# First attention of a language-model tower on one Trainium2 core: which operand of the probability-value matmul is stationary, where the softmax division is done, and what follows from both

## The chip, the core and the metric

The kernel runs on one core of a Trainium2 chip. A core has five engines that run side by side, each with its own instruction queue: TensorE (PE, the matrix engine; its weight loads are listed as PEld), VectorE (DVE), ScalarE (ACT), GpSimd (POOL) and SyncE (SP). They wait for one another through semaphores. TensorE writes its results to PSUM, a small memory of eight banks per partition; the others read them from there. The clock of TensorE is granted by the chip and has two levels, 1.2 and 2.4 GHz, which the profile shows as 0.5 and 1.0. The metric is the time of one execution in microseconds (us). Changes within 0.2% (about 4 us) can't be told from no change here.

## The reference

2048 tokens of width 512 go through an embedding lookup, a first attention block with a feed-forward part, a mixture of 16 experts, a second attention, and a mixture of 8 experts. Only the first attention is touched by the change. It has 16 heads of 32 columns, which all share one key and one value head of 32 columns, and works on sequences of 128 tokens:

```python
q = (h @ wq + bq).reshape(B, S, N_HEADS, HEAD_DIM)
kv = h @ wkv + bkv
k, v = (kv[..., :KV_DIM], kv[..., KV_DIM:])
scores = jnp.einsum('bshd,btd->bhst', q, k) * scale
scores = jnp.where(causal, scores, jnp.finfo(scores.dtype).min)
probs = jax.nn.softmax(scores, axis=-1)
attn = jnp.einsum('bhst,btd->bshd', probs, v).reshape(B, S, H)
x = attn @ wo + bo + res
```

## The kernel before

Everything is in fp32. For large products each operand is cut in a part and a rest of type fp32r, and three products of them are added (`PASSES`); the products inside the first attention (scores, turning, weighing of the values) are plain fp32, and the trace shows each such matmul as two records.

The stage `attention_first` takes the 2048 tokens as 16 tiles of 128, in four groups of four tiles. A group g runs so:

- DVE normalises the next group's tiles (`normalise`), while PE projects the present one: `project(g)` makes the four 128-row chunks of the turned queries and the turned keys (60 fp32r matmuls, line 502), ACT empties each from PSUM into `qT` and `kT` (line 445), and 16 fp32 matmuls make the values (line 508). The value columns are held four times side by side (`QUADS`), 128 in place of 32.
- Then come eight units u, two per tile, each of eight heads of one tile. PE makes a unit's scores (`scores`, lines 520 and 523): twice a bf16 matmul that writes the causal mask into a PSUM bank, and behind it four matmuls with 32 contracted rows. DVE takes the row maximum (`shift`, lines 364 and 366), ACT the exponential (`exponent`, line 450), DVE the sum, its reciprocal and the division of all 1024 columns (`divide`, lines 372 to 376). PE turns the divided probabilities (`turn_probs`, line 532), ACT copies them to `probT` (line 469), and PE weighs the values (`weigh`, line 547): the values are stationary, and the turned probabilities of four heads move, 512 columns, twice. The result has heads on its partitions already. Of each 128 partitions only 32 are used: ACT copies them to `oT` (line 459) and DVE takes the rest (line 358), each twice per unit.
- Once a tile has its two units, PE makes its output (`output`, line 554, 12 fp32r matmuls), and DVE adds it to the residual (`residual`, line 381).

All orders are written out by hand. On PE, unit u is: turn the probabilities of u, scores of u+3, output of the tile before (u = 2, 4, 6), weigh u. After the first two units' scores PE turns the normalised tiles of the next group (line 487), which ACT empties between its first two exponentials, and PE waits for the last of these before the third unit's scores. PSUM has four banks for two units of scores, two for turned probabilities (and turned tiles), and two, `ps_m[0]` and `ps_m[1]`, which the projections, the weighing and the output share; so a weighing into `ps_m[1]` waits until `residual` has read an output from there (semaphore `x1_done`), and every unit's weighing until `rest_of_heads` has read the one before (`o_rest`).

The three groups 0 to 2 run in a loop on PE and ACT, groups 1 and 2 on DVE.

Of the kernel before, what the change touches and what calls it, by code (L numbers as in the profile page):

```python
# [15 lines left out]
P = 128  # L16
D = 512
# [192 lines left out]
PASSES = ((0, 0), (0, 1), (1, 0))  # L210


def attention_first(k, d):
# [27 lines left out]
    vals = k.sb("vals", [P, GT, QUADS * HD])  # L241
# [3 lines left out]
    rsum = k.sb("rsum", [P, AHEAD, UH, 1])  # L245
# [16 lines left out]
    s_ready, shifted, exp_done, prob_ready = (k.sem(n) for n in ("s_ready", "shifted", "exp_done", "prob_ready"))  # L262
    pt_ready, pt_done = k.sem("pt_ready"), k.sem("pt_done")
    pv_ready, o_done, o_rest = k.sem("pv_ready"), k.sem("o_done"), k.sem("o_rest")
# [4 lines left out]
    with k.nc.Block() as block:  # L269
# [45 lines left out]
        def _(v):  # L315
            v.sem_inc(x1_done, FIRST)
            v.sem_inc(o_rest, FIRST)
# [36 lines left out]
            def rest_of_heads(g, u):  # L354
                for r in range(2):
                    q = slice(HD * (2 * (u % 2) + r), HD * (2 * (u % 2) + r + 1))
                    v.wait_ge(o_done, 2 * (g * UNITS + u) + (r + 1))
                    v.tensor_tensor(oT[1][q, :, :], ps_m[r][q, :].rearrange("p (c n) -> p c n", c=KC), oT[0][q, :, :],
                                    ALU.subtract).then_inc(o_rest, 1)

            def shift(g, u):

                v.wait_ge(s_ready, g * UNITS + (u + 1))
# [5 lines left out]
            def divide(g, u):  # L369

                v.wait_ge(exp_done, g * UNITS + (u + 1))
                steps.note(v.tensor_reduce(rsum[:, u % AHEAD, :, 0], prob[:, u % AHEAD, :, :], AX.X, ALU.add))
                steps.settle()
                steps.note(v.reciprocal(rsum[:, u % AHEAD, :, :], rsum[:, u % AHEAD, :, :]))
                steps.settle()
# [3 lines left out]
            def residual(g, b):  # L379
                v.wait_ge(wo_ready, g * GT + (b + 1))  # L380
                v.tensor_tensor(tile(x, g, b), ps_m[1][:, :], tile(x, g, b), ALU.add).then_inc(x1_done, 1)

            def group(g, last):
                if not last:
                    normalise(g + 1, False)
                else:
                    v.wait_ge(t_ready, GROUPS * KC)
                    v.wait_ge(x1_done, FIRST + GT)
                    normalise_ahead(v, steps, ahead, k, x)
                v.wait_ge(v_mm, g + 1)  # L390
                v.tensor_tensor(vals[:, :, :], ps_m[1][:, :].rearrange("p (t n) -> p t n", t=GT),
                                bv_rows[:, :].rearrange("p (t n) -> p t n", t=1).to_broadcast([P, GT, QUADS * HD]),
# [4 lines left out]
                divide(g, 0)  # L397
# [11 lines left out]
                residual(g, GT - 1)  # L409
# [12 lines left out]
            with steps.loop(GROUPS - 2, 4 * GT + 1 + 3 * UNITS) as i:  # L422
                group(i + 1, False)
            group(GROUPS - 1, True)

        @block.scalar
        def _(act):
# [13 lines left out]
            def group(g, last):  # L441
                for c in range(KC + 1):
                    act.wait_ge(qk_mm, g * (KC + 1) + (c + 1))
                    out, bias = (qT[:, c, :], bq[:, c:c + 1]) if c < KC else (kT[:, :], bk4[:, :])
                    act.activation(out, ps_m[c % 2][:, :], ACT.Identity, bias=bias).then_inc(qk_done, 1)

                def exponent(u):
                    act.wait_ge(shifted, g * UNITS + (u + 1))
# [5 lines left out]
                def heads(u):  # L454

                    for r in range(2):
# [2162 lines left out]
```

## Time and profile before

| | us |
|---|---|
| median of three runs | 2160.23 (2158.46 to 2160.46) |
| the profiled execution | 2158.95 |
| its span | 2157.1 |
| PE busy over the span | 1845.6 (86%) |
| DVE, ACT, POOL busy | 1068.3, 629.0, 570.0 |
| first attention, from the first projection to the last residual | 43.03 to 420.60 |

A profile lists records of instructions with start, duration and the tiles they write and read ("out<-in"; for a matmul the moving operand stands first behind the arrow, the stationary one second). A stretch of idle time is put down to what ended it. Matmul records overlap: what one costs in a row of them is the distance of their starts, not their length.

### The profile page before, as it was taken

To read this page: it belongs to the slowest core of one execution; us is meant where nothing else is said; L and a number is where in the kernel's file an instruction comes from. 1 tells how busy PE (TensorE), PEld (TensorE's weight loads), DVE (VectorE), ACT (ScalarE), POOL (GpSimd) and SP (SyncE) were. 2 spreads that over 40 slices of the span, in tenths; PEclk is the share of its full clock that TensorE was granted. 3 is DMA by queue.
4 is the path that set the end of the run, shared out by engine and by line. 5 is a ranking of instruction groups with operands and counts; after the bars stand their busy time and mean duration, and the time that the engine had idled before them with its cause. 6 is when DMAs were issued, how large, how long until landed. Compare 5 with 4: busy or idle time off the path is not lost. (4 is left out here: it accounts for less than half of the span.)

```text
span 2157.1 us, 28104 instructions
## 1 busy us (share of the span) xinstructions
PE 1845.6 (86%) x9288; PEld 1507.2 (70%) x9288; DVE 1068.3 (50%) x1932; ACT 629.0 (29%) x1215; POOL 570.0 (26%) x557
## 2 busy tenths in 40 slices
PE   2998899768999997998979999999994799747991
PEld 2666666447888884676769999999994677626880
DVE  5676574574444446344223333333333787574554
ACT  2435443442222323311112222222222333332331
POOL 5400100043000000004735554644203620003542
PEclk9798988979999998999989999999997899868995
DMA  4200000190100003104664454554323520334446
GB/s 133 79 0 0 0 0 1 42 389 37 40 20 19 0 0 122 59 1 138 233 195 150 149 162 155 168 155 127 120 74 107 163 72 0 117 117 155 136 131 253
DMA packets 91500, 216.86 MB, mean 101 GB/s; under 512 B 12416, under 2 KB 15872, under 8 KB 90112
## 3 DMA queue, kind: packets, MB, share of 16 engines
q1 hardware_dynamic: 49600, 111.57, 15.1%
q0 software_dynamic: 19040, 62.41, 8.9%
q10 hardware_dynamic: 22752, 41.43, 6.3%
q8 instruction: 70, 1.15, 0.2%
q14 instruction: 38, 0.31, 0.0%
HBM read 134.36 MB, written 81.00 MB: 100 GB/s over the span
## 5 line engine op out<-in xcount | busy, mean ns | idle before, releaser
L1755 PE MATMUL m0e_ps_u<-m0e_up,m0e_rowsT 128*128 x632 | 212.6, 336 | 3.3 <-DVE m0e_rowsT_rest L1694 3.0
L1755 PE MATMUL m0e_ps_u<-m0e_up_rest,m0e_rowsT 128*128 x632 | 204.4, 323 | 0.0
L1755 PE MATMUL m0e_ps_u<-m0e_up,m0e_rowsT_rest 128*128 x632 | 203.5, 322 | 0.0
L1701 DVE TENSOR_TENSOR m0e_hid<-m0e_ps_u,m0e_act_up 128x352 f32<-128x352 f32 x79 | 41.4, 524 | 239.8 <-ACT m0e_act_up L1652 239.8
L725 DVE TENSOR_TENSOR h<-ps_p,h 128x512 f32<-128x512 f32 x128 | 88.5, 691 | 105.0 <-PE ps_p L836 103.0
L140 POOL TENSOR_TENSOR norm_rstd<-norm_var_eps,minus_half 128x4 f32<-128x4 f32 x21 | 21.4, 1021 | 394.2 <-DVE norm_var_eps L104 270.6
L1755 PEld LDWEIGHTS m0e_ps_u<-m0e_up,m0e_rowsT 128*128 128x128 f32 x632 | 119.2, 189 | 7.3 <-issue 4.2
L1755 PEld LDWEIGHTS m0e_ps_u<-m0e_up,m0e_rowsT_rest 128*128 128x128 f32 x632 | 119.8, 190 | 0.0
L1755 PEld LDWEIGHTS m0e_ps_u<-m0e_up_rest,m0e_rowsT 128*128 128x128 f32 x632 | 119.3, 189 | 0.0
L1652 ACT ACTIVATE m0e_act_up<-m0e_ps_u 128x352 f32<-128x352 f32 x79 | 36.7, 465 | 263.7 <-PE m0e_ps_u L1755 263.7
L823 PE MATMUL ps_f<-ff_aT,ff_part 128*128 128x512 f32 x256 | 102.1, 399 | 13.1 <-DVE ff_aT_rest L706 8.2
L787 ACT ACTIVATE ps_f<-ps_f,ff_bias 128x512 f32<-128x512 f32 x64 | 42.4, 662 | 238.2 <-PE ps_f L823 238.1
L1623 POOL TENSOR_TENSOR m0e_up_rest<-m0e_raw,m0e_up 128x704 fp32r<-128x704 f32 x60 | 102.3, 1705 | 4.8
L1863 POOL DMA_INDIRECT a_came<-m_result,m_slot x64 | 66.5, 1039 | 136.1 <-POOLq L171 117.2
L823 PE MATMUL ps_f<-ff_aT_rest,ff_part 128*128 128x512 f32 x256 | 101.7, 397 | 0.0
L823 PE MATMUL ps_f<-ff_aT,ff_part_rest 128*128 128x512 f32 x256 | 101.3, 396 | 0.0
L836 PE MATMUL ps_p<-ff_part,gT 128*128 128x512 f32 x256 | 100.9, 394 | 0.0
L836 PE MATMUL ps_p<-ff_part_rest,gT 128*128 128x512 f32 x256 | 100.3, 392 | 0.0
L836 PE MATMUL ps_p<-ff_part,gT_rest 128*128 128x512 f32 x256 | 100.0, 391 | 0.0
L1621 POOL CAST m0e_up<-m0e_raw 128x704 fp32r<-128x704 f32 x60 | 46.3, 772 | 201.6 <-DMA m0e_raw<-in_m_up 201.6
L1259 POOL DMA_INDIRECT m_sorted<-x,m_slot x64 | 62.3, 974 | 138.2 <-DVE m_slot L1071 119.0
L1713 DVE COPY m0e_y<-m0e_ps_d 128x512 f32<-128x512 f32 x79 | 54.6, 691 | 84.4 <-PE m0e_ps_d L1777 84.4
(363 smaller groups left out, 4761.5 us busy)
## 6 DMA issues: line engine op xcount, KB each, us to landing
m0e_raw<-in_m_up SPq DMA_DIRECT2D x64, 352.0 KB, 5.6
m0e_rows<-m_sorted ACTq DMA_DIRECT2D x79, 256.0 KB, 3.0
m_result<-m0e_y ACTq DMA_DIRECT2D x79, 256.0 KB, 3.2
m_sorted<-ff_zeros SPq DMA_DIRECT2D x9, 2048.0 KB, 18.4
m0e_raw<-in_m_down SPq DMA_DIRECT2D x48, 256.0 KB, 2.7
ff_raw<-in_ff SPq DMA_DIRECT2D x8, 1024.0 KB, 6.0
m_rows<-a SPq DMA_DIRECT2D x8, 1024.0 KB, 5.6
m_y<-m_result SPq DMA_DIRECT2D x16, 512.0 KB, 10.7
```

Of the source, the lines that this page charges most:

```text
L725: v.tensor_tensor(t, ps_p[j % 2][:, :], t, ALU.add).then_inc(h_done, 1)
L787: act.activation(f, f, ACT.Gelu_apprx_tanh, bias=bias[m // GROUPS % 2][:, c:c + 1])\
L823: mm = pe.matmul(ps_f[m % 2][c][:, :], fc_weights(q, w, a_, c), aT[t][:, a_, g * GN:(g + 1) * GN], start=(a_ == 0 and p == 0), stop=(a_ == ...
L836: mm = pe.matmul(ps_p[j % 2][:, :], gT[m % 2][t][:, c, j * P:(j + 1) * P], proj_weights(q, w, c), start=(c == 0 and p == 0), stop=(c == SC ...
L1259: pool.indirect_dma_start(r.sorted, bass.IndirectOffsetOnAxis(ap=r.slot[:, t, c:c + 1].bitcast(U32), axis=0), fetched[t % BACK0], None)\
L1621: pool.tensor_copy(part, came).then_inc(cut, 1)
L1623: pool.tensor_tensor(rest, came, part, ALU.subtract).then_inc(split, 1)
L1652: act.activation(act_up[b % 2][:, :], ps_u[b % 2][:, 0, 0:MID0], ACT.Silu).then_inc(acted, 1)
L1701: v.tensor_tensor(hid[b % 2][:, 0:MID0], ps_u[b % 2][:, 1, 0:MID0], act_up[b % 2][:, :], ALU.mult)\
L1713: v.tensor_copy(y[b % 2][:, :], ps_d[b % 2][:, :]).then_inc(y_ready, 1)
L1755: mm = pe.matmul(ps_u[b % 2][:, side, 0:MID0], rowsT[b % 2][x][:, c, :], up[w][:, bass.ds(i, 1), c, side * MID0:(side + 1) * MID0] .rearra ...
L1863: pool.indirect_dma_start(came[t % CAME2][:, c, :], None, r.result, bass.IndirectOffsetOnAxis(ap=r.slot[:, t, c:c + 1].bitcast(U32), axis= ...
```

## The change

The stage `attention_first` is written anew in these points:

- **Weighing.** The turned probabilities of one head (128 by 128) become the stationary operand and the 32 value columns the moving one: eight fp32 matmuls with 32 moving columns per unit in place of two with 512. The result of a tile has tokens on its partitions and all 512 head columns in one bank, `ps_m[0]`. `vals` and the values' projection are 32 columns wide in place of 128.
- **Division.** The probabilities are turned undivided: `turn_probs` waits for the exponential (`exp_done`) and no longer for the division. DVE takes sums and reciprocals per unit (`weights_sum`), and divides once per tile, 512 columns, from `ps_m[0]` into a new tile `o` (`divide`).
- **Turned heads.** PE turns `o` by four transposes per tile into `ps_m[1]` (`turn_heads`); ACT copies it whole to `oT` (`cut_heads`), DVE takes the rest (`rest_of_heads`), each once per tile.
- **Order.** The output of a tile comes one unit later (u = 3, 5, 7) and the turning of its heads at u = 2, 4, 6. Of the last tile of a group both come behind the units, with the first chunk of the next group's projection between them. The chunks of the projection use the two banks as 0, 0, 1, 0, 1 (`BANKS`).
- **Scores.** Both mask matmuls of a unit stand first, and then the eight 32-row matmuls, in turn from one strip of 32 rows and the other, into two banks.
- **Loops.** The groups are written out on PE, ACT and DVE; there are no loops in the stage any more.

```diff
+BANKS = (0, 0, 1, 0, 1)
...
-    vals = k.sb("vals", [P, GT, QUADS * HD])
+    vals = k.sb("vals", [P, GT, HD])
+    o = k.sb("o", [P, 2, D])
...
-            def divide(g, u):
-                v.wait_ge(exp_done, g * UNITS + (u + 1))
-                steps.note(v.tensor_reduce(rsum[:, u % AHEAD, :, 0], prob[:, u % AHEAD, :, :], AX.X, ALU.add))
...
-                v.tensor_tensor(prob[:, u % AHEAD, :, :], prob[:, u % AHEAD, :, :],
-                                rsum[:, u % AHEAD, :, :].to_broadcast([P, UH, P]), ALU.mult).then_inc(prob_ready, 1)
+            def weights_sum(g, u):
+                n = g * UNITS + u
+                at = rsum[:, n // 2 % 2, n % 2 * UH:(n % 2 + 1) * UH, :]
+                v.wait_ge(exp_done, n + 1)
+                steps.note(v.tensor_reduce(at[:, :, 0], prob[:, u % AHEAD, :, :], AX.X, ALU.add))
+                steps.settle(summed)
+                steps.note(v.reciprocal(at, at))
+            def divide(t):
+                v.wait_ge(pv_ready, 2 * t + 2)
+                if t >= 2:
+                    v.wait_ge(ot_ready, t - 1)
+                steps.settle()
+                heads = lambda buf: buf.rearrange("p (m q n) -> p m q n", m=KC, q=QUADS)
+                v.tensor_tensor(heads(o[:, t % 2, :]), heads(ps_m[0][:, :]),
+                                rsum[:, t % 2, :, :].rearrange("p (q m) n -> p m q n", m=KC)
+                                .to_broadcast([P, KC, QUADS, HD]), ALU.mult).then_inc(o_made, 1)
...
                 for u in range(UNITS):
+                    t = g * GT + u // 2
                     if u + 1 < UNITS:
-                        divide(g, u + 1)
+                        weights_sum(g, u + 1)
                     if u + AHEAD < UNITS:
                         shift(g, u + AHEAD)
                     if u % 2 == 0 and u >= 2:
-                        residual(g, u // 2 - 1)
-                    rest_of_heads(g, u)
+                        rest_of_heads(t - 1)
+                    if u % 2 == 1 and u >= 3:
+                        residual(t - 1)
+                    if u % 2 == 1:
+                        divide(t)
...
                 def exponent(u):
-                    act.wait_ge(shifted, g * UNITS + (u + 1))
+                    n = g * UNITS + u
+                    act.wait_ge(shifted, n + 1)
+                    if n >= AHEAD:
+                        act.wait_ge(pt_ready, n - AHEAD + 1)
+                        act.wait_ge(summed, n - AHEAD + 1)
...
-                def heads(u):
-                    for r in range(2):
-                        q = slice(HD * (2 * (u % 2) + r), HD * (2 * (u % 2) + r + 1))
-                        act.wait_ge(pv_ready, 2 * (g * UNITS + u) + (r + 1))
-                        act.copy(oT[0][q, :, :], ps_m[r][q, :].rearrange("p (c n) -> p c n", c=KC)).then_inc(o_done, 1)
+                def cut_heads(t):
+                    act.wait_ge(ot_ready, t + 1)
+                    if t >= 1:
+                        act.wait_ge(wo_ready, t)
+                    act.copy(oT[0][:, :, :], ps_m[1][:, :].rearrange("p (c n) -> p c n", c=KC)).then_inc(ot_cut, 1)
...
                 for r in range(2):
-                    q = 2 * (u % 2) + r
-                    bank = ps_s[:, u % 2, 4 * r:4 * r + 4, :]
-                    pe.matmul(bank, k.ident16[:, :], mask[:, :].rearrange("p (h n) -> p h n", h=4),
-                              start=True, stop=False)
-                    for m in range(KC):
-                        last = pe.matmul(bank[:, m, :], qT[HD * q:HD * (q + 1), m, b * P:(b + 1) * P],
+                    pe.matmul(ps_s[:, u % 2, 4 * r:4 * r + 4, :], k.ident16[:, :],
+                              mask[:, :].rearrange("p (h n) -> p h n", h=4), start=True, stop=False)
+                for m in range(KC):
+                    for r in range(2):
+                        q = 2 * (u % 2) + r
+                        last = pe.matmul(ps_s[:, u % 2, 4 * r + m, :], qT[HD * q:HD * (q + 1), m, b * P:(b + 1) * P],
                                          kT[HD * q:HD * (q + 1), b * P:(b + 1) * P], start=False, stop=(m == KC - 1))
...
             def weigh(g, u):
-                pe.wait_ge(pt_done, g * UNITS + (u + 1))
+                t = g * GT + u // 2
+                pe.wait_ge(pt_done, g * UNITS + u + 1)
                 if u == 0:
-                    pe.wait_ge(qk_done, (g + 1) * (KC + 1))
                     pe.wait_ge(v_done, g + 1)
+                elif u % 2 == 0:
+                    pe.wait_ge(o_made, t)
+                for i in range(UH):
+                    m, q = i % KC, 2 * (u % 2) + i // KC
+                    at = (m * QUADS + q) * HD
+                    last = pe.matmul(ps_m[0][:, at:at + HD], probT[:, u % 2, i, :], vals[:, u // 2, :],
+                                     start=True, stop=True)
+                last.then_inc(pv_ready, 1)
+            def turn_heads(t):
+                pe.wait_ge(o_made, t + 1)
...
                 for c in range(KC):
+                    last = pe.transpose(ps_m[1][:, c * P:(c + 1) * P], o[:, t % 2, c * P:(c + 1) * P], k.ident[:, :])
+                last.then_inc(ot_ready, 1)
...
                     if u % 2 == 0 and u >= 2:
-                        output(g, u // 2 - 1)
+                        turn_heads(t - 1)
+                    if u % 2 == 1 and u >= 3:
+                        output(t - 1)
                     weigh(g, u)
-                output(g, GT - 1)
+                turn_heads(g * GT + GT - 1)
+                if not last:
+                    project(g + 1, (0,))
+                output(g * GT + GT - 1)
```

On PE, unit 2 of group 0 reads so before (`ps_m` receives the weighing and the output, `ps_s` the scores, `ps_t` the turned probabilities):

```order
L532 MATMUL ps_t<-ident,prob 128x128 x8
L520 MATMUL ps_s<-mask,ident 128x512
L523 MATMUL ps_s<-kT,qT 128x128 x4
L520 MATMUL ps_s<-mask,ident 128x512
L523 MATMUL ps_s<-kT,qT 128x128 x4
L554 MATMUL ps_m<-wo_part,oT_part 128x512
...
L547 MATMUL ps_m<-probT,vals 128x512
L546 REGISTER_ALU
L547 MATMUL ps_m<-probT,vals 128x512
```

and so in the change, up to the start of the output in unit 3:

```order
L556 MATMUL ps_t<-ident,prob 128x128 x8
L540 MATMUL ps_s<-mask,ident 128x512 x2
L545 MATMUL ps_s<-kT,qT 128x128 x8
L580 MATMUL ps_m<-ident,o 128x128 x4
L569 MATMUL ps_m<-vals,probT 128x32 x8
L556 MATMUL ps_t<-ident,prob 128x128 x8
L540 MATMUL ps_s<-mask,ident 128x512 x2
L545 MATMUL ps_s<-kT,qT 128x128 x8
L587 MATMUL ps_m<-wo_part,oT_part 128x512
```

The output has moved behind the next unit's scores, four transposes of `o` stand where it was, one mask no longer parts the two halves of the scores, and the weighing is eight matmuls with 32 moving columns.

On DVE, the same unit before (unit 2 of a group: sum, reciprocal and division of unit 3, maximum of unit 5, residual of the first tile, rests of unit 2):

```order
L372 TENSOR_REDUCE rsum<-prob 128x8
L374 RECIPROCAL rsum<-rsum 128x8
L376 TENSOR_TENSOR prob<-prob,rsum 128x1024
L364 TENSOR_REDUCE top<-ps_s 128x8
L366 TENSOR_SCALAR top<-top 128x8
L381 TENSOR_TENSOR x<-ps_m,x 128x512
L358 TENSOR_TENSOR oT_rest<-ps_m,oT_part 32x512
```

and units 2 and 3 in the change:

```order
L373 TENSOR_REDUCE rsum<-prob 128x8
L375 RECIPROCAL rsum<-rsum 128x8
L363 TENSOR_REDUCE top<-ps_s 128x8
L365 TENSOR_SCALAR top<-top 128x8
L357 TENSOR_TENSOR oT_rest<-ps_m,oT_part 128x512
L389 TENSOR_TENSOR x<-ps_m,x 128x512
L383 TENSOR_TENSOR o<-ps_m,rsum 128x512
```

The division of 1024 columns per unit is gone; one of 512 columns per tile stands at the end of every second unit, where it waits for that unit's weighing.

## Rows read from the trace of the kernel before

**Rows 1.** Busy time per engine in groups 1 and 3; PEclk is the granted clock.

```profile
core 0: us, PE busy (x) PEld busy (x) DVE busy (x) ACT busy (x) POOL busy (x), PEclk, DMA share, GB/s
141.07:236.98 95.91, 84.08 (x398) 60.04 (x396) 64.05 (x99) 42.62 (x101) 6.99 (x6) 0.89 0.00 0
332.60:420.60 88.00, 81.61 (x381) 58.03 (x379) 52.14 (x75) 37.55 (x93) 1.02 (x1) 0.90 0.00 1
```

**Rows 2.** Timeline of PE, a unit of group 1 at full clock (start, length, idle before).

```profile
191.64 1.98 PE L547 MATMUL ps_m<-probT,vals 128*128 128x512 f32 x4
193.46 1.04 PE L532 MATMUL ps_t<-ident,prob 128*128 128x128 f32 x8
194.33 0.38 PE L520 MATMUL ps_s<-mask,ident 128*128 128x512 bf16 x1
194.64 1.15 PE L523 MATMUL ps_s<-kT,qT 32*128 32x128 f32 x8
...
197.13 0.50 PE L554 MATMUL ps_m<-wo_part,oT_part 128*128 128x512 f32 x1
...
199.98 1.02 PE L547 MATMUL ps_m<-probT,vals 128*128 128x512 f32 x2
```

**Rows 3.** Timeline of PE, the idle times inside group 1.

```profile
202.38 1.12 PE L547 MATMUL ps_m<-probT,vals 128*128 128x512 f32 x2 [1.38 <-DVE x L381]
...
219.60 1.98 PE L547 MATMUL ps_m<-probT,vals 128*128 128x512 f32 x4 [1.18 <-ACT probT L469]
...
223.65 0.50 PE L554 MATMUL ps_m<-wo_part,oT_part 128*128 128x512 f32 x1 [0.88 <-DVE oT_rest L358]
...
234.13 0.50 PE L554 MATMUL ps_m<-wo_part,oT_part 128*128 128x512 f32 x1 [1.40 <-DVE oT_rest L358]
```

**Rows 4.** Timeline of PE, fp32 matmuls with few moving columns, group 0 and last routing.

```profile
59.35 3.73 PE L508 MATMUL ps_m<-wv,aT 128*128 128x128 f32 x32
62.92 0.38 PE L520 MATMUL ps_s<-mask,ident 128*128 128x512 bf16 x1
...
1878.94 1.84 PE L2267 MATMUL m_ps_q<-wg,m_tanhT 8*128 8x8 f32 x8 [2.91 <-ACT m_tanhT L2242]
```

**Rows 5.** Timeline of PE, the head of group 1, partly at half clock.

```profile
158.24 0.38 PE L520 MATMUL ps_s<-mask,ident 128*128 128x512 bf16 x1
...
171.88 0.61 PE L520 MATMUL ps_s<-mask,ident 128*128 128x512 bf16 x1 [4.14 <-ACT aT L436]
...
183.83 3.78 PE L547 MATMUL ps_m<-probT,vals 128*128 128x512 f32 x4
187.40 1.60 PE L532 MATMUL ps_t<-ident,prob 128*128 128x128 f32 x8
```

**Rows 6.** Busy time in stretches of one granted clock each (columns as in Rows 1).

```profile
62.92:69.07 6.15, 6.15 (x43) 4.68 (x41) 3.48 (x7) 1.70 (x7) 4.63 (x6) 1.00 0.51 168
168.07:188.53 20.46, 16.65 (x54) 11.65 (x55) 6.29 (x9) 8.50 (x22) 0.00 (x0) 0.50 0.00 0
188.55:260.21 71.66, 65.46 (x332) 47.12 (x331) 48.80 (x79) 30.66 (x73) 6.97 (x6) 1.00 0.00 0
260.23:263.62 3.39, 3.09 (x14) 2.13 (x12) 3.29 (x5) 3.33 (x8) 0.00 (x0) 0.50 0.00 0
263.64:267.04 3.40, 0.17 (x2) 0.00 (x0) 0.27 (x1) 3.37 (x10) 0.00 (x0) 1.00 0.00 0
267.54:284.10 16.56, 16.56 (x53) 11.56 (x54) 6.21 (x9) 4.75 (x12) 0.00 (x0) 0.50 0.00 0
356.47:372.85 16.38, 16.38 (x53) 11.38 (x53) 9.01 (x14) 6.41 (x19) 0.00 (x0) 0.50 0.01 2
```

**Rows 7.** Timeline of PE, turning of the tiles in group 2.

```profile
259.76 2.77 PE L487 MATMUL ps_t<-ident,a 128*128 128x128 f32 x12
```

**Rows 8.** Lines of ACT and DVE, first 420 us (busy us, mean ns | idle before).

```profile
L469 ACT COPY probT<-ps_t 128x1024 f32<-128x1024 f32 x32 | 32.4, 1012 | 33.3 <-PE ps_t L532 33.1
L381 DVE TENSOR_TENSOR x<-ps_m,x 128x512 f32 x8 | 5.5, 692 | 9.5 <-PE ps_m L554 9.4
```

More of the change, by code:

```diff
@@ L421, in _ @@
                 replace(g)
-            with steps.loop(GROUPS - 2, 4 * GT + 1 + 3 * UNITS) as i:
-                group(i + 1, False)
-            group(GROUPS - 1, True)
+            for g in range(1, GROUPS):
+                group(g, g == GROUPS - 1)
         @block.scalar
@@ L471, in group @@
                         exponent(u + 2)
-                    heads(u)
+                    if u % 2 == 0 and u >= 2:
+                        cut_heads(g * GT + u // 2 - 1)
+                cut_heads(g * GT + GT - 1)
             turn(0, range(KC))
-            with act.Fori(0, GROUPS - 1) as g:
-                group(g, False)
-            group(GROUPS - 1, True)
+            for g in range(GROUPS):
+                group(g, g == GROUPS - 1)
         @block.tensor
@@ L489, in turn, with project @@
                     last.then_inc(t_ready, 1)
-            def project(g):
-                pe.wait_ge(aT_rest, (g + 1) * KC)
-                pe.wait_ge(o_rest, FIRST + g * 2 * UNITS)
-                for c in range(KC + 1):
-                    if c == 1:
-                        pe.wait_ge(x1_done, FIRST + g * GT)
-                    if c >= 2:
-                        pe.wait_ge(qk_done, g * (KC + 1) + (c - 1))
+            def project(g, some):
+                done = g * (KC + 1)
+                for c in some:
+                    if c == 0:
+                        pe.wait_ge(aT_rest, (g + 1) * KC)
+                        if g >= 1:
+                            pe.wait_ge(o_made, g * GT)
+                    elif c == 2:
+                        if g >= 1:
+                            pe.wait_ge(x1_done, g * GT)
+                    else:
+                        pe.wait_ge(qk_done, done + (c if c == 1 else c - 1))
                     for i in range(KC):
@@ L535, in weigh, with output @@
             def weigh(g, u):
-                pe.wait_ge(pt_done, g * UNITS + (u + 1))
+                t = g * GT + u // 2
+                pe.wait_ge(pt_done, g * UNITS + u + 1)
                 if u == 0:
-                    pe.wait_ge(qk_done, (g + 1) * (KC + 1))
                     pe.wait_ge(v_done, g + 1)
-                else:
-                    pe.wait_ge(o_rest, FIRST + 2 * (g * UNITS + u))
-                for r in range(2):
-                    if r == 1 and u % 2 == 0 and u >= 2:
-                        pe.wait_ge(x1_done, FIRST + g * GT + u // 2)
-                    pe.matmul(ps_m[r][:, :].rearrange("p (h n) -> p h n", h=4), vals[:, u // 2, :],
-                              probT[:, u % 2, 4 * r:4 * r + 4, :], start=True, stop=True).then_inc(pv_ready, 1)
-            def output(g, b):
-                pe.wait_ge(o_rest, FIRST + 2 * (g * UNITS + 2 * (b + 1)))
-                for c in range(KC):
-                    for n, (t, w) in enumerate(PASSES):
-                        last = pe.matmul(ps_m[1][:, :], oT[t][:, c, :], wo_parts[w][:, c, :],
+                elif u % 2 == 0:
[8 more added lines that the diff above has]
+                pe.wait_ge(o_made, t + 1)
+                if t % GT == 0:
+                    pe.wait_ge(qk_done, (t // GT + 1) * (KC + 1))
+                else:
+                    pe.wait_ge(x1_done, t)
+                for c in range(KC):
+                    last = pe.transpose(ps_m[1][:, c * P:(c + 1) * P], o[:, t % 2, c * P:(c + 1) * P], k.ident[:, :])
+                last.then_inc(ot_ready, 1)
+            def output(t):
+                pe.wait_ge(ot_rest, t + 1)
+                for c in range(KC):
+                    for n, (part, w) in enumerate(PASSES):
+                        last = pe.matmul(ps_m[1][:, :], oT[part][:, c, :], wo_parts[w][:, c, :],
                                          start=(c == 0 and n == 0), stop=(c == KC - 1 and n == len(PASSES) - 1))
@@ L558, in group @@
             def group(g, last):
-                project(g)
+                if g == 0:
+                    project(g, (0,))
+                project(g, (1, 2, 3, 4))
+                project_values(g)
                 pe.wait_ge(qk_done, (g + 1) * (KC + 1))
@@ L579, in _ @@
             pe.wait_ge(cut_rest, len(cut_weights))
-            with pe.Fori(0, GROUPS - 1) as g:
-                group(g, False)
-            group(GROUPS - 1, True)
+            for g in range(GROUPS):
+                group(g, g == GROUPS - 1)
 def feed_forward(k, d):
```

64 lines of the change are left out of this document (32 added, 32 removed).

## Prediction

> **What bounds the kernel now.** I read the busy time by group first, then the timeline of PE inside a group, then stretches of one granted clock.
>
> The first attention is bound by PE. In group 1 PE is busy for 84.08 of 95.91 us, DVE for 64.05, ACT for 42.62 [rows 1]. So what DVE and ACT lose gains only where PE waits for them, and the change is priced by PE's work, PE's waits and PE's clock.
>
> A unit at full clock is back to back on PE [rows 2]: weighing 1.82 us (191.64 to 193.46), turning 0.87 (0.109 per transpose), scores 2.80 (194.33 to 197.13), an output 2.85 (197.13 to 199.98). Of the scores, 0.31 is from a mask to the first 32-row record, so a half is 0.31 + 1.09. PE idles in group 1 for 1.38, 0.88 and 1.40 us and twice 1.18 [rows 3], 6.0 in all: for the residual that must read the shared bank, for `probT`, and for the rests of the heads.
>
> The head of a group is different. From the first scores at 158.24 to the third unit's scores at 171.88 it is ACT that sets the pace, with exponentials and the next group's turned tiles in turn; PE's last wait there is 4.14 us [rows 5]. Behind it PE works at half clock (0.50, the level of 1.2 GHz): 16.65 us of busy time in group 1, 16.56 and 16.38 in groups 2 and 3 [rows 6]; group 0 is alike. Each such us could be half a us, so some 33 us of the stage lie in these four stretches.
>
> **The change, part by part.** Times are differences against the profiled execution.
>
> 1. *Weighing.* Two matmuls with 512 moving columns become eight with 32, each with a stationary operand of 128 columns to load; as each is two records, 4 records per unit become 16. What does a record with few moving columns cost? With 128 columns 32 records take 3.57 us (59.35 to 62.92), 0.112 each; with 8 columns eight take 1.84 us at half clock, 0.23 each and so at most 0.115 at full clock [rows 4]. The columns went down 16 times and the price not at all: the load sets it. A unit is 16 x 0.112 = 1.79 us for 1.82, over 32 units **-1 us**. If loads were free it would be a quarter, 0.45, and 43 us less; both rows stand against that. The values' projection keeps its 32 records per group and its price: 0.
>
> 2. *Masks together.* One change between mask and 32-row matmuls goes. A mask of 512 columns costs like a record of the output, 2.85 / 12 = 0.24; the scores become 0.24 + 0.31 + 1.09 + 8 x 0.112 = 2.54 us, 0.26 less. It counts 29 times: in groups 0 to 2 the first two units lie before the wait for ACT, and only the first one shortens that chain. **-8 us**.
>
> 3. *Strips in turn.* Neighbouring 32-row records now use different rows of the array and different banks. No row of before shows two such neighbours. One end: they run one after the other, as neighbours of the same strip do, 0. The other: two for the price of one, 8 x 0.112 = 0.90 us per unit, 29 times, -26. I take **-26**. The nearest row is that of the 32-row matmuls: 8 of them in 1.09 us though each brings a load [rows 2], so a load and a stream overlap there on the same strip already; on two strips there is less to share. The Trainium skill ("TensorEngine Tiling (Array Packing)", Key Properties) says that different tiles of the array execute loads and matmuls in parallel. By that rule the term is -26 too; no run here shows it yet.
>
> 4. *Turned heads.* 64 transposes at 0.109: **+7 us**.
>
> 5. *Waits.* The 6.0 us per group go: the output's bank is no longer the weighing's, and the rests are taken one unit ahead of their use. New ones: `turn_heads` at u = 6 waits for the division, 0.1 + 0.69 us [rows 8] less the 0.87 of turning, 0; the weighing of unit 6 waits for `probT`, 1.01 us [rows 8] and 0.2 to start, less the 0.44 of turned heads, 0.8; behind unit 7 the division is bare, 0.9. So -4.3 per group, **-17 us**. The wait from turned heads to rests (copy and subtraction, some 1.6) is hidden by the first projection chunk, 12 x 0.23 = 2.7; without that cover it would be 4 x 1.6. The waiting `divide` holds the next unit's sum and maximum back on DVE, but these scores come 0.87 + 1.7 us later anyway, and the division takes 0.9. In group 0 the second chunk waits for the first's bank, **+1**.
>
> 6. *DVE, ACT, loops.* The division of 1024 columns, 48 casts and 48 rests go, hidden by PE in every unit: 0. SP and POOL keep their rows. Written-out loops: 0, since PE shows no gap where a group begins.
>
> So far -1 - 8 - 26 + 7 - 17 + 1 = -44 us.
>
> 7. *The clock.* In group 1 PE starts its third scores at 171.88 and is never idle, yet the clock stays at 0.50 until 188.53, 1.1 us after the first weighing with its 512-column records (183.83 to 187.40) [rows 5, 6]. Scores and one turning alone, 12 us of them, hadn't raised it. In each group it had fallen behind the two units of scores in a row: in group 0 PE was busy throughout at 1.00 from 62.92 to 69.07 and then at half clock, in groups 1 and 2 it stands at 0.50 from 168.07 and 260.23 on [rows 6]. Other work can raise it: at 263.63, in the middle of 16 transposes on end, it rose without any wide record [rows 6, 7]. So the change takes away the work that raised it. The next wide records behind the third scores are those of `output` in unit 3. Bounds: nothing is lost if the turning, which now meets two masks on end, raises it as early as before; if it rises only halfway through that output, the work at half clock is 5 scores of 1.64, 4 turnings, 3 weighings, 0.44 and 1.4, together 18.9 us of full-clock work, costing 18.9 more where before 8.3 were lost: 10.6 per group, 42 in all. The nearest row is that of the transposes at 259.76: turning and masks on end are like them, records with all 128 rows and 128 or more moving columns, but fewer of them. So I take the middle, **+22 us**.
>
> **Forecast**: -44 + 22 = -22 us, 2137 for the profiled execution; the median lies 1.3 higher: 2138.
>
> **Rivals.**
>
> *A. The strips don't run side by side, and the clock stays low: slower.* Term 3 is 0, so -18. Scores are then 2.54 us, mostly of narrow work (32 rows, or 32 moving columns in the weighing), and nothing before the output raises the clock: 5 x 2.54 + 3.5 + 5.4 + 0.44 + 1.4 = 23.4 us at half clock, 15.1 more per group, +60. Between two outputs stand two weighings, two scores and 0.44 us of turned heads; like the two units of scores in a row at 62.92 that can make it fall again, for some 5 us per group, +20. Sum +62: 2222. It decides where PE works at 0.50 from the third scores to unit 3. For it: the raise behind the weighing in all four groups. Against: the raise at 263.63.
>
> *B. Strips one after the other, clock as before*: -18, 2142.
>
> *C. Strips side by side, clock as before*: -44, 2116. For B and C: the clock held from 188.55 to 260.21 through scores, weighings and outputs [rows 6]. The Trainium skill ("TensorE: Matmul & The Clock Gate", Part 1) has the clock follow how busy the PE has been; by that rule PE, which stays busy, keeps its clock, and the time is that of B or C. The trace agrees only in part: 16 us of unbroken work stood at 0.50.
>
> *D. Loads are cheap*, against term 1: 43 less, some 2095.
>
> **How the numbers follow.** Side by side or not is near even; that narrow records don't lift the clock is more likely than not, some 0.7. Forecast 0.38, with its own range from 2110 (clock near as before) to 2165 (clock low to the first output, with a fall behind it), of which 0.32 is faster, 0.03 the same, 0.03 slower. A 0.33, B 0.13, C 0.13, D 0.03. What a measurement tells from no change is 0.2%, 4 us. Faster 0.32 + 0.13 + 0.13 + 0.03 = 0.61, same 0.03, slower 0.36. The range 2105 to 2225 leaves out D, the lower part of C and the upper part of A, some 0.17.
>
> **What would show it.** The weighing's records stand 0.112 apart at full clock (term 1; 0.03 would be D). The 16 score records of a unit take 0.9 us and not 1.8 (term 3). PE's idle time in groups 1 and 2 falls by 4 us each. The clock rises before the first output of each group and holds to the next group's head; a rise only in unit 3, and falls between outputs, is A. The forecast is wrong if scores keep 2.5 us, or if the granted clock of the groups, 0.89 before, falls below 0.8.

## The result, and the profile after

| | before | change |
|---|---|---|
| median of the runs, us | 2160.35 | 2111.74 |
| their spread | 2158.46 to 2160.94 | 2108.59 to 2113.36 |
| the profiled execution, its span | 2158.95, 2157.1 | 2111.62, 2109.8 |
| first attention, first projection to last residual | 377.57 | 332.59 |
| PE in it: busy, idle | 339.06, 38.51 | 306.26, 26.33 |
| PE busy at a granted clock of 0.50 in it | 72.52 | 81.50 |

The change takes 0.9776 of the time before (95% interval 0.9761 to 0.9792), 48.6 us less, where 22 less were forecast. Of the 47.3 us by which the spans differ, 45.0 lie in the first attention.

Busy time in the changed kernel: groups 1 and 3, then the whole stage. Groups are cut at the second chunk of the projection here, since the first now stands ahead of the output before it.

```profile
131.34:216.84 85.50, 78.80 (x510) 65.75 (x508) 49.27 (x83) 35.42 (x89) 7.00 (x6) 0.82 0.00 1
...
299.18:375.34 76.16, 70.48 (x481) 59.19 (x479) 36.03 (x59) 29.55 (x80) 1.02 (x1) 0.89 0.00 1
...
42.75:375.34 332.59, 306.26 (x2016) 255.88 (x2016) 175.97 (x295) 136.60 (x348) 42.91 (x40) 0.86 0.05 15
```

Against [rows 1], group 1 went from 95.91 to 85.50 us (its own first chunk is out, that of group 2 is in) and group 3 from 88.00 to 76.16 (its first chunk is out and none is in, so some 3 us of this are the cut). DVE fell from 64.05 to 49.27 in group 1, which by itself gains nothing, since PE is still the bound.

Timeline of PE, a unit at full clock:

```profile
95.68 0.65 PE L580 MATMUL ps_m<-ident,o 128*128 128x128 f32 x4
96.17 1.87 PE L569 MATMUL ps_m<-vals,probT 128*128 128x32 f32 x16
97.88 1.07 PE L556 MATMUL ps_t<-ident,prob 128*128 128x128 f32 x8
98.78 0.59 PE L540 MATMUL ps_s<-mask,ident 128*128 128x512 bf16 x2
99.31 1.16 PE L545 MATMUL ps_s<-kT,qT 32*128 32x128 f32 x16
100.40 0.50 PE L587 MATMUL ps_m<-wo_part,oT_part 128*128 128x512 f32 x1
```

Beside [rows 2]: scores from 98.78 to 100.40 take 1.62 us, not 2.80; weighing 1.71 (96.17 to 97.88), not 1.82; turned heads 0.49 per tile. Taken singly, the 16 score records stand in pairs: the first two start at 99.310 and 99.317, the next pair 0.21 later, and then one pair every 0.112. The weighing's records, too, stand 0.112 apart.

Timeline of PE, what is left of the waits in group 1, and the last output of group 3:

```profile
161.74 1.03 PE L540 MATMUL ps_s<-mask,ident 128*128 128x512 bf16 x2 [3.60 <-ACT aT L448]
...
164.72 1.97 PE L556 MATMUL ps_t<-ident,prob 128*128 128x128 f32 x8
...
202.71 1.97 PE L569 MATMUL ps_m<-vals,probT 128*128 128x32 f32 x16 [0.57 <-ACT probT L484]
...
210.85 0.66 PE L580 MATMUL ps_m<-ident,o 128*128 128x128 f32 x4 [0.78 <-DVE o L383]
...
370.00 0.50 PE L587 MATMUL ps_m<-wo_part,oT_part 128*128 128x512 f32 x1 [1.40 <-DVE oT_rest L357]
```

The waits of [rows 3] are gone; 0.57 for `probT` and 0.78 for the division are new, as forecast (0.8 and 0.9). The output at 370.00 has no projection chunk ahead of it and waits 1.40, which the forecast had left out; those of groups 0 to 2, which have one, don't wait. The head still waits for ACT (3.60), and its third unit's scores, at half clock, take 2.98 us (161.74 to 164.72).

All stretches at 0.50 in the stage, the last line their sum (PE: its busy time in them):

```profile
63.23:90.53 27.30, 23.47 (x124) 17.91 (x126) 11.70 (x17) 13.83 (x36) 19.09 (x19) 0.50 0.47 154
145.15:175.87 30.72, 25.37 (x131) 18.96 (x132) 15.45 (x27) 13.47 (x35) 5.96 (x5) 0.50 0.00 1
237.31:250.96 13.65, 8.78 (x44) 6.02 (x46) 4.14 (x6) 9.14 (x22) 0.00 (x0) 0.50 0.00 0
257.79:261.20 3.41, 3.41 (x18) 2.51 (x19) 3.26 (x6) 1.50 (x4) 0.00 (x0) 0.50 0.00 0
291.92:295.33 3.41, 3.41 (x11) 2.73 (x10) 0.69 (x1) 0.59 (x1) 0.00 (x0) 0.50 0.00 0
319.23:332.88 13.65, 13.65 (x72) 10.72 (x70) 6.68 (x10) 5.71 (x18) 0.00 (x0) 0.50 0.00 1
370.43:373.84 3.41, 3.41 (x10) 2.66 (x9) 0.00 (x0) 0.00 (x0) 0.00 (x0) 0.50 0.00 0
sum 95.55, PE 81.50 PEld 61.52 DVE 41.92 ACT 44.24 POOL 25.05; mean PE 11.64 PEld 8.79 DVE 5.99 ACT 6.32 POOL 3.58
```

The same sum over the five stretches of before, of which [rows 6] shows four:

```profile
sum 81.92, PE 72.52 PEld 50.35 DVE 39.31 ACT 36.14 POOL 15.05; mean PE 14.50 PEld 10.07 DVE 7.86 ACT 7.23 POOL 3.01
```

The clock falls earlier in groups 0 and 1 (63.23 and 145.15, at the first scores and still in the values' projection). But it rises ahead of the first output in every group, and after this rise it falls only for short pieces of 3.41 until the next group's head. Around the rise in group 1 the timeline of PE reads:

```profile
169.47 3.62 PE L569 MATMUL ps_m<-vals,probT 128*128 128x32 f32 x16
172.91 1.95 PE L556 MATMUL ps_t<-ident,prob 128*128 128x128 f32 x8
174.65 1.06 PE L540 MATMUL ps_s<-mask,ident 128*128 128x512 bf16 x2
175.64 1.25 PE L545 MATMUL ps_s<-kT,qT 32*128 32x128 f32 x16
176.82 1.97 PE L569 MATMUL ps_m<-vals,probT 128*128 128x32 f32 x16
```

Group 1 is at 0.50 through a whole narrow weighing (3.62 us) and rises at 175.87, inside the scores; groups 0, 2 and 3 rise inside scores too (90.53, 250.96, 332.88), in group 2 before any weighing. No output stood there, on which the forecast had counted.

### The profile page after: what moved, and what is told of

Its sections match the earlier page's. It is cut to its first block and busy times, and to the rows that moved or that the text cites. A ratio compares the mean times of both kernels' runs of the same rounds, so it can differ in the third digit from the quotient of the medians.

```text
span 2109.8 us, 28651 instructions
## 1 busy us (share of the span) xinstructions
PE 1813.6 (86%) x9736; PEld 1521.6 (72%) x9736; DVE 1004.7 (48%) x1868; ACT 600.1 (28%) x1167; POOL 570.5 (27%) x557
```

## The experiments

Medians are of several runs, except for the second row of the change; the other figures are of the profiled executions. "Idle" is PE's in the first attention, "at 0.50" its busy time at that clock.

| | median us | stage | PE busy | idle | at 0.50 |
|---|---|---|---|---|---|
| before | 2160.35 | 377.57 | 339.06 | 38.51 | 72.52 |
| change | 2111.74 | 332.59 | 306.26 | 26.33 | 81.50 |
| the change once more | 2105.78 (one) | 328.39 | 295.19 | 33.20 | 55.16 |
| strips serial | 2172.16 | 390.45 | 365.89 | 24.56 | 175.23 |
| scores as before | 2230.10 | 449.26 | 429.39 | 19.87 | 271.22 |
| before, strips in turn | 2134.42 | 349.89 | 290.83 | 59.06 | 52.77 |
| scores as before, wide weighing | 2161.05 | 381.77 | 356.81 | 24.96 | 119.26 |
| strips in turn, wide weighing | 2103.19 | 322.19 | 296.87 | 25.32 | 62.15 |
| waits filled | 2101.58 | 321.42 | 302.97 | 18.45 | 40.51 |
| output early | 2176.80 | 392.55 | 330.38 | 62.17 | 131.68 |
| strips serial, wide weighing | 2134.30 | 350.44 | 326.81 | 23.63 | 91.90 |
| filled and wide | 2095.35 | 315.09 | 301.46 | 13.63 | 37.11 |
| filled, wide, wide values | 2092.02 | 310.87 | 289.78 | 21.09 | 6.69 |

**The changed kernel once more.** No edit.

> The changed kernel once more, for a second profiled execution. Theory (the stretches at 0.50 begin and end by what PE does): they lie at the same places of each group within a few us, and PE's busy time at 0.50 in the first attention is 81.5 us again, within 5. Rival (chance sets much of where they lie): single groups differ by 5 us or more of busy time at 0.50, as groups 1 and 2 of the first profile do (25.4 and 8.8 + 3.4 us), though the program is the same.

```profile
151.09:168.15 17.06, 9.14 (x46) 6.39 (x48) 7.61 (x9) 11.36 (x30) 3.57 (x3) 0.50 0.00 0
...
sum 71.65, PE 55.16 PEld 41.23 DVE 27.45 ACT 38.56 POOL 11.66; mean PE 5.01 PEld 3.75 DVE 2.50 ACT 3.51 POOL 1.06
```

The rival holds: 55.16 against 81.50, and group 1's long stretch has 9.14 us of busy time for 25.37. The same program differs by 26 us of PE work at half clock, so 13 us, of which 7 come back as idle time, nearly all of it in the groups' heads; differences of a few us between single profiles say nothing about the clock.

**Strips serial.**

```diff
-                for m in range(KC):
-                    for r in range(2):
+                for r in range(2):
+                    for m in range(KC):
```

> Both masks stay together, but the eight 32-row matmuls go strip by strip again: first the four of one strip, then the four of the other. Theory (the side by side strips are the bulk of the gain): a unit's 16 records take 1.79 us and not 0.90, 32 units, +26 to +30 against the changed kernel's 2112: 2140, clock about as it is (0.86 in the stage). Rival A of the prediction (serial strips and narrow records keep the clock down): PE at 0.50 from the third scores to unit 3 in each group, 2170 to 2220. Rival (the order of the strips matters little, the masks did it): 2112 to 2118.

Ratio to before 1.0048 (1.0034 to 1.0062): half a per cent slower than before. A unit at full clock, the first output of group 1, two stretches at 0.50, and the sum of all of those:

```profile
213.06 0.59 PE L540 MATMUL ps_s<-mask,ident 128*128 128x512 bf16 x2
213.59 1.71 PE L545 MATMUL ps_s<-kT,qT 32*128 32x128 f32 x16
215.23 0.66 PE L580 MATMUL ps_m<-ident,o 128*128 128x128 f32 x4
```

```profile
205.02 0.80 PE L587 MATMUL ps_m<-wo_part,oT_part 128*128 128x512 f32 x1
```

```profile
190.13:210.61 20.48, 20.48 (x85) 17.08 (x83) 9.08 (x15) 6.75 (x19) 0.00 (x0) 0.50 0.00 1
...
282.29:309.60 27.31, 27.31 (x120) 23.27 (x119) 11.21 (x18) 9.84 (x28) 0.00 (x0) 0.50 0.00 1
...
sum 184.66, PE 175.23 PEld 140.90 DVE 70.44 ACT 70.40 POOL 24.55; mean PE 10.31 PEld 8.29 DVE 4.14 ACT 4.14 POOL 1.44
```

The records go from 1.09 to 1.64 us per unit, 0.55 and not 0.90; 32 units make 18 us of the 60. The other 42 are put down to the clock: PE has 175.23 - 81.50 = 94 us more of busy time at half clock, worth up to 47. This is rival A of the prediction at work: in groups 1 to 3 the clock, but for pieces of 3.4 us, stays low from the third scores into the first output (which starts at 205.02, 306.26 and 396.53) and rises about where it ends (210.61, 309.60 and 401.76). Against before that is (175.23 - 72.52) / 2 = 51 us, where A had 60 + 20.

**Scores as before**: one mask, four of one strip, the other mask, four of the other; the rest as in the change. The first line below is that of the loop in which the mask matmul stands.

```diff
                 for r in range(2):
...
-                for m in range(KC):
-                    for r in range(2):
+                    for m in range(KC):
```

> The scores wholly as before (mask, four, mask, four), the rest as in the change. Theory: one more change between mask and 32-row matmuls per unit, 0.26 x 32 = +8 over the run with serial strips: 2148. Then weighing, turned heads, waits and clock together are worth 2160 - 2148 = 12. Rival (a change between mask and strip is hidden): as the run with serial strips, 2140.

1.0320 (1.0281 to 1.0360), 70 us slower than before and 58 slower than serial strips; both theory and rival missed it.

```profile
402.50:457.11 54.61, 54.61 (x210) 44.82 (x210) 17.78 (x26) 17.27 (x53) 0.00 (x0) 0.50 0.00 1
...
sum 280.90, PE 271.22 PEld 222.15 DVE 90.50 ACT 92.98 POOL 29.36; mean PE 20.86 PEld 17.09 DVE 6.96 ACT 7.15 POOL 2.26
```

In the last group PE works 54.61 us without a gap at 0.50. Of the 58 us, (271.22 - 175.23) / 2 = 48 are clock. The rest is what the second change between mask and strips costs, some 15 us by the busy time less half of that at 0.50, less 5 us of idle time. So without the new scores, the rest of the change (weighing, division, order) would have cost 70 us.

**The kernel before with only the new scores.**

```diff
-                v.wait_ge(s_ready, g * UNITS + (u + 1))
+                v.wait_ge(s_ready, 2 * (g * UNITS + (u + 1)))
...
+                    pe.matmul(ps_s[:, u % 2, 4 * r:4 * r + 4, :], k.ident16[:, :],
+                              mask[:, :].rearrange("p (h n) -> p h n", h=4), start=True, stop=False)
+                for m in range(KC):
+                    for r in range(2):
...
```

> The kernel before with only the scores of the change: both masks first, then the strips in turn; weighing with 512 moving columns, division per unit and outputs as before. Theory (the scores are a matter of PE alone, and PE is the bound): 2.80 to 1.62 us per unit, 29 to 32 units, -34 to -38, and the clock rises behind the wide weighing as before: 2160 - 34 = 2126. Rival (with shorter scores the waits for probT, divide and the shared bank take their place, since DVE has 64 of 96 us per group): under half of it comes through, 2143 or more. Rival (clock: wide weighing raises it earlier than narrow): 2160 - 34 - 9 = 2117.

0.9875 (0.9858 to 0.9891), 26 us faster, between the theory and the first rival. PE's busy time falls by 48.2 us: 38 of it is work, nearly all of it the 1.18 per unit, and (72.52 - 52.77) / 2 = 10 the clock, about the 9 of the second rival, though one profile alone doesn't show so small a difference in it. But its idle time rises by 20.6:

```profile
190.06 1.93 PE L548 MATMUL ps_m<-probT,vals 128*128 128x512 f32 x2 [3.49 <-DVE x L381]
...
203.98 1.13 PE L548 MATMUL ps_m<-probT,vals 128*128 128x512 f32 x2 [0.58 <-DVE x L381]
...
207.16 1.98 PE L548 MATMUL ps_m<-probT,vals 128*128 128x512 f32 x4 [1.18 <-ACT probT L469]
```

The bank that weighing and output share is late now ([rows 3] had 1.38 for it, here 3.49 and 0.58). These are waits that the rest of the change takes away: from this run to the change idle time falls from 59.06 to 26.33.

**Scores as before, weighing with 128 moving columns.** A head's 32 value columns stand in a block of 128 that is zero otherwise, and the four heads of a block are added up in PSUM, which gives the same result. DVE writes the value columns by four instructions per group in place of one.

```diff
-                    at = (m * QUADS + q) * HD
-                    last = pe.matmul(ps_m[0][:, at:at + HD], probT[:, u % 2, i, :], vals[:, u // 2, :],
-                                     start=True, stop=True)
+                    last = pe.matmul(ps_m[0][:, m * P:(m + 1) * P], probT[:, u % 2, i, :],
+                                     vals[:, u // 2, q * P:(q + 1) * P], start=(q == 0 and m == 0), stop=(q == QUADS - 1 and m == KC - 1))
```

> The run with scores as before (2230), and in it the weighing with 128 moving columns for 32: the value columns of a head stand in a block of 128 whose other columns are zero, and the heads of a bank are added up, so that the result is the same. Theory (the moving columns of the weighing decide whether the clock rises and holds, while the price of a record at full clock stays 0.112): records 0.112 apart as with 32 columns, PE's busy time at 0.50 in the first attention falls from 271 towards the 73 of the kernel before, and the time to 2130 to 2160. Rival (it is the many loads, or the number of records, that keeps the clock down): no change, 2222 to 2238. Rival (four times the columns cost time in themselves): above 2240.

2161.05 against 2230.10: 69 us with a wider operand whose added columns are zeros.

```profile
sum 130.40, PE 119.26 PEld 96.66 DVE 44.65 ACT 42.14 POOL 32.41; mean PE 19.88 PEld 16.11 DVE 7.44 ACT 7.02 POOL 5.40
```

The time at 0.50 falls by 152 us, and half of that is 76. It is not the loads nor the count of records, which are the same. The sums in PSUM and DVE's four instructions came with the width and were not tried alone.

**Strips in turn, weighing with 128 columns**: the same edit in the changed kernel.

> The changed kernel with the same weighing of 128 moving columns (zeros beside the 32). Theory (width feeds the clock): PE's busy time at 0.50 in the first attention, 82 and 55 us in two executions of the changed kernel, falls to 53 or less, as with the wide weighing of the kernel before and turned strips: 2098 to 2106. Rival (with the strips in turn the clock has what it needs, and width adds nothing): 2106 to 2114.

0.9726 (0.9702 to 0.9749), 8.5 us below the change. At full clock the wide weighing costs 0.08 us more than the narrow one (95.64 to 97.43, 1.79 for 1.71):

```profile
95.64 1.95 PE L574 MATMUL ps_m<-vals,probT 128*128 128x128 f32 x16
97.43 0.82 PE L562 MATMUL ps_t<-ident,prob 128*128 128x128 f32 x6
```

All four executions (2099.73 to 2105.54) lie below all five of the change, but only just below the one of 2105.78: that the run is faster is shown, how much of the 8.5 us would hold is not. The 62.15 us at 0.50 lie between the change's two executions, so that the gain comes from the clock is likely but not shown by this one profile.

**Waits filled.**

```diff
+FILL = (8, 14, 8)
...
+            def fill(times):
+                for i in range(times):
+                    pe.matmul(ps_m[1][:, :], k.ident16[:, :], mask[:, :], start=True, stop=True)
...
+                    if c == 2 and g >= 1:
+                        fill(FILL[0])
...
                     turn(g + 1)
+                    fill(FILL[1])
                     pe.wait_ge(aT_ready, (g + 2) * KC)
+                else:
+                    fill(FILL[2])
                 scores(g, 2)
```

> The changed kernel with mask matmuls of 512 columns, whose result nobody reads, where PE waits for ACT in a group's head: 8 before the third chunk of turned tiles, 14 before the third unit's scores, 8 there in the last group. Theory (the waiting in the head brings the clock down, and the low clock behind it is paid for on PE's path): the stretches at 0.50 behind the wait (some 14, 14, 10 and 14 us in the first profile) go, half of each is gained: 2085 to 2100. Rival (narrow records bring the clock down, with or without the waits): 2106 to 2114. Rival (the fill itself delays the scores, 14 x 0.22 = 3.0 us at full clock and 6 at half, against a wait of 3.6): up to 8 us slower.

0.9717 (0.9689 to 0.9746), 10 us below the change, 1.6 above the range of the theory and below those of the rivals. The third unit's scores of group 1, and the sum:

```profile
157.13 4.87 PE L500 MATMUL ps_m<-mask,ident 128*128 128x512 bf16 x14
161.84 0.59 PE L547 MATMUL ps_s<-mask,ident 128*128 128x512 bf16 x2
162.36 1.16 PE L552 MATMUL ps_s<-kT,qT 32*128 32x128 f32 x16
163.45 0.77 PE L563 MATMUL ps_t<-ident,prob 128*128 128x128 f32 x5
```

```profile
sum 40.95, PE 40.51 PEld 31.18 DVE 14.80 ACT 16.73 POOL 4.77; mean PE 5.06 PEld 3.90 DVE 1.85 ACT 2.09 POOL 0.60
```

The scores start 0.10 us later than in the change (161.84 for 161.74), but now at full clock, 1.61 us where they took 2.98. So the wait for ACT was followed by half clock that wide records in its place avoid. That the idle time itself brought the clock down isn't shown, since the fill puts wide records there and not merely work; and the clock still falls without a wait, at 225.73 in the values' projection, where PE is busy throughout.

**Output early.**

```diff
                         turn_heads(t - 1)
-                    if u % 2 == 1 and u >= 3:
                         output(t - 1)
```

> The changed kernel with the output of a tile right behind its turned heads (u = 2, 4, 6), as before, and not one unit later. Theory (the delay by a unit hides the cut and the rest): the output waits for the copy of probT, the exponential of u + 2, the cut and the rest, some 3.6 us at u = 2 and 4 and 1.5 at u = 6, four groups: +25 to +35, 2137 to 2147. Rival (the waits only move, since PE then finds probT ready at once): under +10.

1.0063 (1.0043 to 1.0083), 65 us above the change, twice what the theory said. The waits themselves are shorter than expected. The first records of the outputs among the lines of PE in the stage (busy, mean ns, idle before them):

```profile
L587 PE MATMUL ps_m<-wo_part,oT_part 128*128 128x512 f32 x64 | 34.6, 541 | 23.2 <-DVE oT_rest L357 23.2
```

and the sum of the stretches at 0.50:

```profile
sum 155.11, PE 131.68 PEld 101.40 DVE 61.81 ACT 50.73 POOL 20.48; mean PE 5.06 PEld 3.90 DVE 2.38 ACT 1.95 POOL 0.79
```

The outputs wait 23.2 us for the rests where the change has its one wait of 1.40, so 22 more and not 35; the stage's idle time grows by 36, the waits for `probT` and the heads included. The remainder is the clock, (131.68 - 81.50) / 2 = 25: 26 stretches at 0.50 lie all over the groups, where the change has 7. So in this run the delay of the output by a unit is worth more than the waits it hides.

**Strips serial, weighing with 128 columns.**

> Masks together, strips one after the other, weighing with 128 moving columns: the fourth corner beside strips serial and narrow (2172), strips in turn and narrow (2112), strips in turn and wide (2103). In the records a unit's scores are 1.64 us serial and 1.09 in turn, 32 x 0.55 = 18 us of work at full clock. Theory (the strips in turn feed the clock as well as saving work, so that with narrow records they gain 60, 18 of them work and 42 clock, and with wide ones little more than the work): 2103 + 18 to 28 = 2121 to 2131. Rival (width and strips act on the clock apart from each other): 2103 + 60 = 2163.

2134.30, a little above the theory's range and far from the rival's. With narrow weighing the strips in turn gain 2172.16 - 2111.74 = 60 us, with wide weighing 2134.30 - 2103.19 = 31, of which 18 are work. What one of the two gives to the clock, the other needn't. Whether the strips in turn act on it because two of them run at once, or only because the narrow stretch becomes shorter, no run here separates.

**Filled and wide**, and the same with the values' projection 128 columns wide:

```diff
-                        last = pe.matmul(ps_m[0][:, j * HD:(j + 1) * HD], aT[:, i, j * P:(j + 1) * P], wv4[:, i, 0:HD],
+                        last = pe.matmul(ps_m[0][:, j * P:(j + 1) * P], aT[:, i, j * P:(j + 1) * P], wv4[:, i, :],
```

> The changed kernel with both: the fill of the group's head (2101.6 alone) and the weighing with 128 moving columns (2103.2 alone). Theory (both gain by the clock, and the fill takes away most of what is left at 0.50): PE's busy time at 0.50 in the first attention, 40 and 62 us with one of them, falls to 10 to 35, and the time to 2092 to 2100. Rival (they gain the same stretches): 2100 to 2104.

> As the run with fill and wide weighing, and the values' projection too with 128 moving columns in place of 32 (3.48 us as before for 3.65). Theory (the narrow projection ahead of the first scores helps the clock to fall there): 1 to 4 us below that run. Rival (the fill has made up for it): the same within 2.

2095.35, ratio 0.9706 (0.9690 to 0.9722), a little below the rival's range and inside the theory's, with 37.11 us at 0.50, slightly more than it asked. With wide values 2092.02, 0.9685 (0.9669 to 0.9701), 20 us below the change: the fastest version here. The step from 2095.35 to 2092.02 is as the theory asked, but under the 4 us that can be told from none; the projection itself is no shorter for it, 3.78 us wide and 3.70 narrow (group 0 of these two runs). The whole stage and all its time at 0.50:

```profile
43.65:354.52 310.87, 289.78 (x2071) 238.77 (x2090) 180.37 (x307) 136.84 (x348) 42.93 (x40) 0.99 0.05 16
```

```profile
154.59:158.00 3.41, 3.41 (x10) 1.22 (x8) 0.00 (x0) 3.38 (x11) 0.00 (x0) 0.50 0.00 0
349.14:352.56 3.42, 3.28 (x8) 2.62 (x9) 0.08 (x1) 0.00 (x0) 0.00 (x0) 0.50 0.00 0
sum 6.83, PE 6.69 PEld 3.83 DVE 0.08 ACT 3.38 POOL 0.00; mean PE 3.35 PEld 1.92 DVE 0.04 ACT 1.69 POOL 0.00
```

The granted clock of the stage is 0.99, where it was 0.89 before and 0.86 in the change, and PE's busy time is 16.48 us less than in the change though it has 74 more matmuls to fill the waits.

## Why the prediction was right and wrong

The direction, the bound (PE) and the place were right, and the range held the time. The step that failed is number 7, "So I take the middle, **+22 us**": the clock. It put in half the cost of a clock that stays low up to the first output; the runs show it rising inside the scores, well ahead of that, and +4.5 us or less in the place of +22. Without the step the forecast would have been 2116. Step by step, against the two profiles:

1. *Weighing*: "the load sets it" holds in that the moving columns don't. With 32 and with 128 of them the records stand 0.112 apart, and the 16 take 1.71 and 1.79 us. Forecast -1, measured 0.11 x 32 = -3.5.
2. and 3. *Masks and strips*: forecast 2.54 and then 1.64 us per unit, measured 2.17 (serial) and 1.62. The sum, -34, is right, its parts are not: the strips gain 0.55 per unit and not 0.90, the masks 0.63 and not 0.26. That the two errors cancel is luck. Side by side was rated "near even"; it came, in pairs of records 0.007 apart. The Trainium skill ("TensorEngine Tiling (Array Packing)", Key Properties) has different tiles execute loads and matmuls in parallel, and the trace agrees.
4. *Turned heads*: 0.49 x 16 = +8 for +7.
5. *Waits*: -16 forecast, -12.2 measured. The waits inside the groups came nearly as told, 22.6 us before and 6.8 after, the 1.40 of the last output among them; but scores that are shorter reach ACT's wait earlier, and in the last group it grew from 0.99 us to the 2.20 before 319.06.
6. *DVE, ACT, loops*: nothing shown against 0.
7. *Clock*: PE's busy time at 0.50 went from 72.52 to 81.50, so +4.5 us, and in the second execution to 55.16, so -8.7. The step's bounds were 0 and 42 (their middle is 21), and the change came out near the lower one, in the second execution below it. That narrow weighing keeps the clock down in this kernel is shown: with scores as before it takes 271.22 us at 0.50, and 119.26 with the same records made wide. What the step left out is that the strips in turn act the other way: with narrow weighing they take the time at 0.50 from 175.23 to 81.50. It counted on the next wide record. With serial strips that is right in groups 1 to 3, where the clock rose about where the first output ends; with strips in turn it rose inside the scores in all four, in both executions. The nearest row was named in the step itself, a rise without any wide record at 263.63; it was weighed as "fewer of them" instead of asking what the scores would be like once two strips ran at once. The row was also misread: the 16 transposes come as the 12 of [rows 7] and, behind a wait, the four below, and the rise lies in the last of these, not in the middle of the 16:

```profile
262.74 1.07 PE L487 MATMUL ps_t<-ident,a 128*128 128x128 f32 x4 [0.21 <-ACT aT L436]
```

The profiled execution fell 25 us below its forecast. 17 of them are this step, 2 lie outside the stage, and 6 are work and waits: PE's busy time less half of that at 0.50 fell by 37.3 us where the steps had 28, its idle time by 12.2 where they had 16. Of the 9 us of work, 2.5 are the weighing and 3.5 the three units' scores ahead of ACT's wait, which came back as idle time; the rest isn't placed.

Rival A's mechanism is real, and its condition, strips not side by side, is what failed: run by itself it gave 2172 for a forecast of 2222. Rival B, the same with the clock as before, is excluded by the same run. Rival C was nearest, 2116, and partly by luck: the time at 0.50 is near that of before, but it lies elsewhere and moves by 26 us from one execution to the next. D is excluded by the records, 0.112 apart.

The Trainium skill ("TensorE: Matmul & The Clock Gate", Part 1) has the clock follow how busy the PE has been. By that rule B or C would come out, and C nearly did; but where busy is what the profile records, the 54.61 us at 0.50 without a gap speak against it, and so do the two runs, 69 us apart, that differ in the width of the weighing's moving operand and what comes with it.

## What to carry to other kernels

Price a change of matmul shape twice: once by the records at full clock, and once by what the stretch looks like to the clock; the second was up to 69 us here for the same records. Parts of a change can be worth little or harm alone and much together: the rest of the change without the new scores cost 70 us, the new scores alone gained 26 and ran into waits, both gained 49. Where PE waits inside a stage or moves few columns under a price set by the loads, unused width and matmuls into a free bank can cost little and pay through the clock: 20 us here.

## What the runs showed that was not expected

- With moving columns that hold only zeros, at 0.08 us per unit at full clock, PE's time at 0.50 went from 271.22 to 119.26 us.
- PE stood at 0.50 for 54.61 us without idling once.
- Two executions of one program differ by 26 us in PE's work at 0.50 in one stage, and by 6 us in time.
- Idle time of PE was paid more than once: with outputs made early, 36 us more of it came with 65 us more of time.
